# An attention band added to the scores by GpSimd instead of VectorE, in a patch embedding, windowed attention and routed LSTM kernel

### What does this kernel compute?

```python
scores = einsum('bhnd,bhmd->bhnm', q, k) * D ** -0.5       # 16 x 16 per image and head
dist = abs(idx[:, None] - idx[None, :])
out = 0
for ws in (9, 17):
    mask = dist <= ws // 2
    attn = softmax(where(mask, scores, -max), axis=-1)
    out = out + einsum('bhnm,bhmd->bhnd', attn, v)
out = out / 2
h = h + out @ proj_w.T + proj_b
# then: layernorm, router (top 2 of 8), and for every expert an LSTM over the images:
#   gates = x_t @ Wi + h @ Wh + b;  c = sig(f) * c + sig(i) * tanh(g);  h = sig(o) * tanh(c);  y = h @ Wo + bo
```

### Which lines change?

The narrow band is added by VectorE as before. The wide band is added by GpSimd, from `s_a` into the buffer `xn`, whose content (the normed rows) TensorE has transposed by then. GpSimd waits for VectorE's sum of the two score halves (`summed`) and signals `banded`, for which VectorE waits before its second row maximum; it reads that maximum's source and the subtraction's from `xn`. In GpSimd's order the first round's adds stand between the weights' differences and the doubling of the cell gate's weights, and the last round's behind the reduction over partitions. `LINKS`, the number of increments of VectorE's semaphore in one round, falls by four: the two adds that are gone, and the two sums that signal `summed` instead.

```diff
-LINKS = 72
+LINKS = 68
@@ names of the semaphores
-            q_copied v_copied kx_ready scores_ready split_ready shifted exp_ready p_ready ax_ready axT_ready
+            q_copied v_copied kx_ready scores_ready split_ready summed banded shifted exp_ready p_ready ax_ready axT_ready
@@
+        def band(w):
+            return cst[:, C_BAND + w * PATCHES:C_BAND + (w + 1) * PATCHES].unsqueeze(1).to_broadcast([P, 32, PATCHES])
@@ VectorE
                 def shift(z, w):
 
-                    band = cst[:, C_BAND + w * PATCHES:C_BAND + (w + 1) * PATCHES] \
-                        .unsqueeze(1).to_broadcast([P, 32, PATCHES])
-                    one(z, lambda z: tt(keys(B[z]["s_b"]), keys(B[z]["s_a"]), band, ALU.add))
-                    one(z, lambda z: dve.tensor_reduce(small(z, 0, 32), keys(B[z]["s_b"]), AX_X, ALU.max))
-                    one(z, lambda z: tt(keys(B[z]["s_b"]), keys(B[z]["s_b"]), per_row(z, 0), ALU.subtract),
+                    if w == 0:
+                        one(z, lambda z: tt(keys(B[z]["s_b"]), keys(B[z]["s_a"]), band(0), ALU.add))
+                    src = B[z]["xn_f" if w else "s_b"]
+                    one(z, lambda z: dve.tensor_reduce(small(z, 0, 32), keys(src), AX_X, ALU.max),
+                        "banded" if w else None)
+                    one(z, lambda z: tt(keys(B[z]["s_b"]), keys(src), per_row(z, 0), ALU.subtract),
                         None, (2, w + 1), "shifted")
 
                 for z in range(STREAMS):
-                    one(z, lambda z: tt(B[z]["s_a"], B[z]["s_b"], B[z]["s_e"], ALU.add), "split_ready")
+                    one(z, lambda z: tt(B[z]["s_a"], B[z]["s_b"], B[z]["s_e"], ALU.add), "split_ready", ready="summed")
                     shift(z, 0)
@@ GpSimd, behind the weights' differences
             pool.wait_ge(S["diff_ready"], EXPERTS)
+
+            def wide_band(i):
+                for z in range(STREAMS):
+                    pool.wait_ge(pair["summed"][z], i + 1)
+                    pool.tensor_tensor(B[z]["xn_f"].rearrange("p (r k) -> p r k", k=PATCHES),
+                                       B[z]["s_a"].rearrange("p (r k) -> p r k", k=PATCHES), band(1), ALU.add
+                                       ).then_inc(pair["banded"][z], 1)
+
+            pool.wait_ge(S["const_in"], 16)
+            wide_band(0)
             pool.wait_ge(S["bias_in"], 16)
             pool.wait_ge(S["w_hid_in"], 16)
@@ GpSimd, behind the reduction over partitions
             pool.partition_all_reduce(sums[:, 1, :], sums[:, 0, :], P, bass.bass_isa.ReduceOp.max
                                       ).then_inc(S["sums_ready"], 1)
+
+            wide_band(1)
```

### What does the profiler show before the change?

One profiled execution on the slowest core, in us unless ns is written; L12 is line 12 of the kernel. 1 busy time (PEld: TensorE's weight loads), 2 busy tenths in 40 slices (PEclk: granted clock), 3 DMA queues, 4 the chain that ended last, 5 costly groups with the idle time before them and its releaser, 6 DMA issues.

```text
span 634.3 us, 19889 instructions
## 1 busy us (share of the span) xinstructions
PE 581.1 (92%) x7984; PEld 239.2 (38%) x7984; DVE 493.4 (78%) x1684; ACT 372.5 (59%) x1116; POOL 111.6 (18%) x288
## 2 busy tenths in 40 slices
PE   5967784687999999999999999999999999999997
PEld 2433543355233333333333333333333333333334
DVE  0576776877888888888888888888888888888885
ACT  1233753243666666666666666666666666666663
POOL 1380000000121121121121121121121121112111
PEclk9987777776999999999999999999999999999998
DMA  8950000003112212121222111221212221111210
GB/s 295 393 194 2 1 1 3 1 2 64 34 52 60 62 58 56 52 55 57 75 52 58 52 56 57 73 59 52 55 52 59 66 64 52 57 52 58 67 60 10
DMA packets 34251, 41.63 MB, mean 66 GB/s; under 512 B 7256, under 2 KB 19816, under 8 KB 34160
## 3 DMA queue, kind: packets, MB, share of 16 engines
q1 hardware_dynamic: 34160, 40.37, 20.9%
HBM read 39.12 MB, written 1.25 MB: 64 GB/s over the span
## 4 chain that ended last, share of the span: by engine, by line
PE 86%; DVE 6%; issue 4%; ACT 2%; DMA 2%; SPq 0%; DVEq 0%
PE quad L384 30%; PE quad L397 26%; PE quad L407 12%; PE quad L427 5%; PE quad L268 4%; PE quad L275 2%; PE quad L341 1%; PE quad L334 1%; PE quad L310 1%; ACT w L488 1%; DVE bn L679 1%; DMA work<-in_patches_dram 1%; PE quad L350 1%; PE quad L294 1%; PE quad L297 1%
## 5 line engine op out<-in xcount | busy, mean ns | idle before, releaser
L384 PE MATMUL quad<-w,xm 128*32 128x512 f16 x3072 | 257.4, 384 | 0.5 <-DVE xm L882 0.5
L560 ACT ACTIVATE work<-quad 128x384 f32<-128x384 f32 (+1 forms) x512 | 182.1, 382 | 52.4 <-PE quad L397 52.1
L397 PE MATMUL quad<-w,h 128*32 128x512 f16 x3072 | 212.3, 381 | 0.3
L957 POOL TENSOR_TENSOR mix<-hc 128x64 f32<-128x64 f32 x256 | 89.5, 350 | 464.2 <-DVE hc L871 451.8
L838 DVE SCALAR_TENSOR_TENSOR work<-work 128x256 f32<-128x256 f32 x256 | 109.4, 428 | 69.4 <-ACT work L560 69.2
L565 ACT ACTIVATE work<-work 128x128 f32<-128x128 f32 x256 | 79.9, 312 | 95.3 <-DVE work L845 95.3
L397 PEld LDWEIGHTS quad<-w,h 128*32 128x32 f16 x3072 | 57.9, 94 | 134.2 <-DVE h L861 76.9
L407 PE MATMUL quad<-cst,work 128*128 128x128 f32 x256 | 84.1, 328 | 5.7 <-DVE work L855 3.0
L384 PEld LDWEIGHTS quad<-w,xm 128*32 128x32 f16 x3072 | 69.6, 95 | 46.3 <-issue 1.6
L407 PEld LDWEIGHTS quad<-cst,work 128*128 128x128 f32 x256 | 35.5, 139 | 123.4 <-DVE work L855 122.3
L855 DVE SCALAR_TENSOR_TENSOR work<-work 128x128 f32<-128x128 f32 x256 | 74.8, 292 | 6.5 <-ACT work L565 1.1
(11 more groups left out here) (137 smaller groups left out, 322.9 us busy)
## 6 DMA issues: line engine op xcount, KB each, us to landing
work<-scr_c SPq DMA_DIRECT2D x64, 256.0 KB, 3.3
work<-scr_m SPq DMA_DIRECT2D x64, 128.0 KB, 3.3
work<-in_patches_dram SPq DMA_DIRECT2D x4, 768.0 KB, 10.1
mix<-in_patches_dram SPq DMA_DIRECT2D x4, 768.0 KB, 11.3
w<-in_w_in_dram SPq DMA_DIRECT2D x1, 2048.0 KB, 13.2
mix<-in_w_in_dram SPq DMA_DIRECT2D x1, 2048.0 KB, 18.1
w<-in_w_hid_dram SPq DMA_DIRECT2D x1, 2048.0 KB, 18.7
out_dram<-h SPq DMA_DIRECT2D x16, 64.0 KB, 3.0
```

Of the source, the lines that this page charges most:

```text
L384: pe.matmul(gates(g, par)[32 * q:32 * q + 32], xm[:, par, part, 32 * e:32 * e + 32], w16[:, e, w, :], start=n == 0, stop=False)
L397: m = pe.matmul(gates(g, par)[32 * q:32 * q + 32], h16[:, 1 - par, part, 32 * e:32 * e + 32], w16[:, e, w, :], start=False, stop=n == 2)
L560: act.activation(gt[:, g, gates], gate_bank[g][par][:, gates], ACT.Tanh, scale=unscaled).then_inc(pair[ready][g], 1)
L957: pool.tensor_tensor(ring[:, 4 * g:4 * g + 4, at:at + PATCHES], by_choice[:, :, 0, :], by_choice[:, :, 1, :], ALU.add).then_inc(pair["mixe ...
```

### How long did it take before?

| | |
|---|---|
| time, median of 3 runs | 637.52 us |
| all runs | 637.72, 637.52, 631.94 us |
| profiled execution: its own time / span | 636.42 / 634.3 us |
| TensorE busy | 581.1 us (92%) |
| VectorE busy | 493.4 us (78%) |
| ScalarE busy | 372.5 us (59%) |
| GpSimd busy | 111.6 us (18%) |
| mean granted clock of TensorE | 0.943 |

### Faster or slower?

Change in run time: -0.69%.

The kernel after took 632.23 us (median of 20 runs, 628.84 to 636.64) and the kernel before 637.31 us (median of 20 runs, 631.94 to 641.64). The ratio is 0.9931 with a 95% interval of 0.9910 to 0.9953, that is 4.4 us less (3.0 to 5.7). Executions of one and the same kernel lie up to 10 us apart, so the medians and the interval count and not a single pair.

A forecast was written before the change was run, and what follows sets the result against it. The prediction took TensorE's wait for stream 0's second exponential, led by VectorE, as the bound in both attention rounds: 0.6 (last) + 0.9 (first) - 0.2 (contention) = 1.3 us less, for 636.2 us, between 632.0 and 638.5.

The forecast's parts named there:

- Stream 1's gives slack behind the busy TensorE: Softmax, both rounds: only stream 0's add stands ahead of TensorE's wait; removing stream 1's add gives only slack, no counted gain.
- the forecast's term: Last round's softmax: 0.6 us gained, the distance from stream 0's add to the next operation's start, less overlap.
- the same order of the two chains: Beyond stream 0's exponential, TensorE's block (end 122.69 us, last round) is tighter than the chain to stream 0's transpose (122.37).
- The forecast took back 0.2 us for VectorE beside GpSimd: GpSimd's later scaling of the cell gate's weights runs beside more VectorE work, taking 0.2 us off the gain.
- The way to a slower kernel that the forecast named: First round's softmax: GpSimd and VectorE obstruct each other, some five VectorE operations take 0.9 us longer, giving 641 us.

### Why the forecast held, and where its sum fell short

**The main cause.** The kernel became faster by 4.4 us (3.0 to 5.7) because VectorE no longer makes the four wide adds of about 0.7 us in the softmax. With these adds put back into the changed kernel, all else of the change kept, it took 636.44 us against 636.44 us for the kernel before (ratio 1.0001, 0.9970 to 1.0032). Semaphores, buffers and GpSimd's order therefore bring and cost nothing that shows, within 2 us. About 2.1 us of the 4.4 are read at the two waits where the adds stood; the rest goes with TensorE's clock, and how it comes about isn't shown.

**Direction and size.** Forecast was 636.2 us, a gain of 1.3 us, between 632.0 and 638.5; measured were 632.23 us and a gain of 4.4 us. That the gain is small, that it comes from VectorE's order ahead of the heads' products, and that the recurrent stage only starts earlier was right. The size was off by a factor of three, and the measured time lies 0.2 us inside the lower end of the range: that it lies inside is owed to the scatter of the kernel before, for which the range was made wide, and not to the sum.

**The step that failed: "Stream 1's gives slack behind the busy TensorE", in the first round.** The forecast counted one add for each round and put stream 1's into slack behind TensorE's block of twelve matmuls, because in the last round the block ended at 122.69 us and stream 0's transpose at 122.37. For the last round that was right: from stream 1's sum of scores to the heads' products three executions with the adds took 16.64 to 16.78 us and four without took 16.02 to 16.26, 0.6 us less, just the forecast's term, with a block of 7.81 to 8.07 us in each. VectorE alone became 1.2 us shorter in that stretch (16.40 and 15.18 us to the end of the transpose), and the block kept TensorE back. For the first round the forecast took the same order of the two chains, and there it does not hold. VectorE's chain became 1.7 us shorter (17.12 and 15.42 us), since stream 1's add also stands ahead of stream 0's transpose in VectorE's fixed order, and the block took 7.05 to 7.09 us in four of seven executions. Where the old code ran beside a block of 7.05 us, TensorE waited 0.76 us for the transpose. Three executions with the adds took 16.93 to 17.58 us, three without 15.50 to 15.56; a fourth without, whose block took 8.24 us, took 16.64. That is 1.5 us on average where the forecast had 0.9, and 2.1 us for both rounds where it had 1.3. With the adds made five times, 11.5 us more on VectorE, the kernel lost 10.4 us (7.8 to 13.1), and the same two stretches became 11.2 us longer.

**The term that was missing: TensorE's clock.** 2.1 us lies under the lower end of the measured 3.0 to 5.7 us, so about 2.3 us of the best estimate is in no wait of the softmax. The forecast let the clock be the same in both kernels. The mean granted clock was 0.949 on average over the 20 executions of the changed kernel, 0.944 over 47 later executions of the kernel before, and 0.943 over 12 with VectorE's adds put back. To take 2.1 us at the low level out of the kernel before would raise it to 0.945 only. What is left of the difference is worth about 2 us, an estimate from these clocks and times. So the changed kernel held the high level longer, by about what is missing; why it did isn't shown. The change made in the last round alone brought 2.0 us (0.3 to 3.8), in the first alone 0.4 us (-1.6 to 2.4), which doesn't tell where.

One pair of traces shows what the clock does: the q, k, v products of stream 0 in the last round, twelve matmuls, took 5.3 us from their start to stream 1's first product at the low level (89.83 to 95.11 us) and 2.7 at the high one (87.43 to 90.14), though no instruction of them differs. Its place is not bound to the code: with the same matmuls up to there, the granted clock first fell between 36.5 and 39.1 us in five executions, behind a wait of TensorE of 2.8 to 3.0 us, and between 29 and 30 us in three others, behind a wait of 2.0 us. That wait was for VectorE, whose four scalings of stream 1 took 3.0 to 4.0 us there instead of 1.1, beside the weights' differences on GpSimd. All operations of the change come later; how often this overlap comes in either kernel isn't shown. The Trainium skill, page "TensorE: Matmul & The Clock Gate", section "What's actually happening", says that the number of slow matmuls at a kernel's start varies from run to run of one kernel. No run here shows such a start, as the granted clock was 1.00 over the first 27 us in all; what varies here are the later falls, and the kernel before alone ranged from 631.3 to 642.8 us. That the gain hangs on the exact place of the q, k, v products is unlikely: with two operations of together 1.4 us put ahead of them the changed kernel lost 1.7 us, give or take 2.6.

**GpSimd.** The forecast had 1.3 us for its add; it took 1.6 to 1.8. Its result was ready about 7 us ahead of use for stream 0, as forecast, and 5 us for stream 1, and the weights' scaling ended 3.2 us later than before, 2.3 by the forecast (50.85 against 47.66 us), 13 us ahead of its reader. The forecast took back 0.2 us for VectorE beside GpSimd: the four subtractions beside the adds took 0.92 us, where the kernel before had three at 0.69 and one at 0.91, the row maxima 0.69 as ever, 0.7 us more over both rounds. The Trainium skill, page "GPSIMD Engine Reference", section "Key points", says that GpSimd shares its SBUF interfaces with VectorE and is in contention with VectorE instructions of two SBUF inputs; the slower subtractions, which have two inputs, and the unchanged maxima, which have one, agree with that. The way to a slower kernel that the forecast named, 641 us by such contention, did not come: the operations that slowed did so by a third (0.23 us each). An add of 1.63 and 1.64 us beside GpSimd stands in the traces of both kernels and is not of the change.

### What carries over to other kernels?

When two streams share an engine that works in a fixed order, an operation of stream 1 can stand ahead of stream 0's next product. Compare the ends of the two chains that meet at each wait, in each round by its own rows. If they are within a few tenths of a microsecond, work it out for either chain ending last and give the range between: work taken from one chain shows only until the other ends last (0.6 us of 1.2 in the last round here), while work added to it shows almost in full (10.4 us of 11.5). Where executions of the same kernel differ by ten microseconds, one pair of traces gives the mechanism but not the size: here the pair's 6.7 us held 2.1 us of the change's own waits.

### What did the runs show of the hardware?

The granted clock alternated between 2.4 and 1.2 GHz through the whole attention stage, and in different places in executions of the same instructions; the twelve-matmul block took 5.39 to 8.24 us accordingly. A GpSimd add on 128x512 in float32 with a broadcast band took 1.6 to 1.8 us, about 2.5 times VectorE's 0.69. A VectorE subtraction that started during it took 0.92 us instead of 0.69, and ended 0.55 us behind the end of GpSimd's add in all four cases of the changed kernel's trace; a VectorE row maximum beside it kept its 0.69 us. Beside GpSimd's differences of the weights, VectorE's two-input additions on 128x512 took 1.75 and 1.77 us instead of 0.69 in the kernel changed in the last round alone, in an execution in which they overlapped.
